# Two slot lists, one per choice, for the routed experts of a fused transformer kernel

### What is the reference?

```python
x = x + 0.5 * moe(layernorm(x))          # stage m1
x = x + attention(layernorm(x))          # stage z, 16 heads, causal
x = x + 0.5 * moe(layernorm(x))          # stage m2
...                                      # an fp4 MLP, a second attention, the fp4 MLP again

def moe(xf):                             # 8 routed experts, top 2, and 2 shared ones, hidden 256
    shared = sum(ffn(xf, sw1[i], sw2[i], sw3[i]) for i in range(2))
    logits = xf @ router_w.T + expert_bias
    rw, sel = jax.lax.top_k(logits, 2)
    rw = softmax(rw)
    combine = einsum('tk,tke->te', rw, one_hot(sel, 8))
    out = sum(combine[:, e, None] * ffn(xf, w1[e], w2[e], w3[e]) for e in range(8))
    return out + shared

def ffn(x, w1, w2, w3):
    return silu(x @ w1.T) * (x @ w3.T) @ w2.T
```

### What was edited?

The slots become two lists of 39 tiles each (32 for the tokens and 7 for the rounding of 8 experts), 78 tiles in 39 pairs and 20 quads. Counting, ordering, positions and owners are done once for each list; the first list does without gates (a column of ones), and its slots are loaded when the first 32 scatters have landed. The first list's results are loaded at quad 13 and added to X, scaled by the gate there, 4 tiles in each of the pairs 30 to 37; at the end only the second list's results are loaded and added. In the attention stage the value projections move from among the transposes to among the first maxima, TensorE gets matmuls without use (24 ahead of the transposes, 2 after each block), two memsets go to GpSimd and one behind the statistics, and ScalarE runs an extra small Sqrt.

```diff
-SLOT_TILES = 72
+
+LIST_TILES = NT + E_ROUTED - 1
+SLOT_TILES = 2 * LIST_TILES
 SLOTS = SLOT_TILES * P
 ROW = D + 2
-QUADS = SLOT_TILES // QT
+QUADS = -(-SLOT_TILES // QT)
...
+def keep_busy(nc, C, bank, n):
+
+
+    for _ in range(n):
+        nc.tensor.matmul(bank, C["identb"][:, :], C["after_query"][:, :], start=True, stop=True, skip_group_check=True)
...
+    tiles_of = lambda q: min(QT, SLOT_TILES - q * QT)
+    held = lambda u: sum(tiles_of(q) for q in range(u, QUADS, RING))
+    landed = lambda u, n: 16 * (turn * held(u) + min(QT * n, held(u)))
...
+                def load_back(k):
+
+                    for part in range(PARTS):
+                        c = slice(part * NT * D // PARTS, (part + 1) * NT * D // PARTS)
+                        sp.dma_start(YB[k][:, c], y_dram[k * TOKENS:(k + 1) * TOKENS, :].rearrange("(p t) c -> p (t c)", p=P)[:, c]).then_inc(back[k][part], 16)
                 sp.wait_ge(sent1, SENT)
-                sp.wait_ge(sent2, SENT)
                 for q in range(QUADS):
+                    if q == LIST_TILES // QT:
+
+                        sp.wait_ge(sent2, SENT)
                     if q >= RING:
 
                         sp.wait_ge(y_sent[q % RING], landed(q % RING, q // RING))
-                    sp.dma_start(xq[q % RING][:, :, :], xs_dram[q * W:(q + 1) * W, :].rearrange("(j p) c -> p j c", p=P)).then_inc(xq_loaded[q % RING], 16)
+                    if q == LIST_TILES // QT + RING:
+                        load_back(0)
+                    rows_of = xs_dram[q * W:q * W + tiles_of(q) * P, :]
+                    sp.dma_start(xq[q % RING][:, 0:tiles_of(q), :], rows_of.rearrange("(j p) c -> p j c", p=P)).then_inc(xq_loaded[q % RING], 16)
                 for u in range(RING):
...
+                load_back(1)
...
-                tag(0, g1)
+
+                g_.tensor_copy(XN[:, :, D:D + 1].bitcast(I32), ids[:, 0, :].unsqueeze(2)).then_inc(tagged, 1)
+                g_.memset(XN[:, :, D + 1:D + 2], 1.0).then_inc(tagged, 1)
+                pool.wait_ge(tagged, 2)
                 pool.wait_ge(xn_ready, NT)
                 pool.wait_ge(padded, 16)
                 pool.wait_ge(dest_ready, 1)
                 send(0, sent1)
                 pool.wait_ge(sent1, SENT)
-                tag(1, g2)
+                g_.tensor_copy(XN[:, :, D:D + 1].bitcast(I32), ids[:, 1, :].unsqueeze(2)).then_inc(tagged, 1)
+                pool.wait_ge(gates_ready, 2)
+                g_.tensor_copy(XN[:, :, D + 1:D + 2], g2[:, :].unsqueeze(2)).then_inc(tagged, 1)
+                pool.wait_ge(tagged, 4)
                 pool.wait_ge(dest_ready, 2)
                 send(1, sent2)
...
-                    if n == 0:
-
-                        pe.wait_ge(counted, 1)
+                    if n in (0, COUNT2):
+
+                        k = 1 if n else 0
+                        pe.wait_ge(counted, k + 1)
                         pe.wait_ge(ones_set, 1)
                         pe.wait_ge(tables_loaded, 64)
-                        cv = cnt[:, :, :].rearrange("p t e -> p (t e)")
+                        cv = (one1, one2)[k][:, :, :].rearrange("p t e -> p (t e)")
...
-                pe.wait_ge(owners_ready, 1)
+                pe.wait_ge(owners_ready, 2)
...
-                    if n == 3:
+                    if n == GATES_AT:
...
+                def order(k, hidden_at):
+
+
+                    dve.wait_ge(summed, k + 1)
+                    st.done(v.tensor_copy(tot[:, :, :], pm[:, 0:NT * 8].rearrange("p (t e) -> p e t", e=8)))
+                    st.done(v.tensor_tensor_scan(incl[:, :], restart[:, :], tot[:, :, :].rearrange("p e t -> p (e t)"), 0.0, ALU.mult, ALU.add))
+                    iv = incl[:, :].rearrange("p (e t) -> p e t", e=8)
+                    st.count(v.tensor_tensor(pos[:, :, :], iv, tot[:, :, :], ALU.subtract))
+                    st.done(v.tensor_scalar(tiles[:, :], iv[:, :, NT - 1], 1.0 / P, 0.5 - 0.5 / P, ALU.mult, ALU.add))
+                    shared_hidden(hidden_at)
+                    st.done(v.tensor_scalar(tiles[:, :], tiles[:, :], ROUND, None, ALU.add))
+                    st.done(v.tensor_scalar(tiles[:, :], tiles[:, :], ROUND, float(P), ALU.subtract, ALU.mult))
+                    st.done(v.tensor_tensor_scan(cum[:, :], ones[:, 0:8], tiles[:, :], 0.0, ALU.mult, ALU.add))
+                    st.count(v.tensor_tensor(base[:, :], cum[:, :], tiles[:, :], ALU.subtract))
+                    st.done(v.tensor_tensor(pos[:, :, :], pos[:, :, :], pm[:, NT * 8:2 * NT * 8].rearrange("p (t e) -> p e t", e=8), ALU.add))
+                    st.done(v.tensor_tensor(pos[:, :, :], pos[:, :, :], base[:, :].unsqueeze(2).to_broadcast([P, 8, NT]), ALU.add))
 
                 def position(one, p, k):
 
 
                     st.done(v.tensor_tensor(one[:, :, :], one[:, :, :], pos[:, :, :].rearrange("p e t -> p t e"), ALU.mult))
                     st.done(v.tensor_reduce(p[:, :], one[:, :, :], AX.X, ALU.add))
-                    v.tensor_copy(dest[:, k, :], p[:, :]).then_inc(dest_ready, 1)
+                    v.tensor_scalar(dest[:, k, :], p[:, :], float(k * LIST_TILES * P), None, ALU.add).then_inc(dest_ready, 1)
+
+                def owners(k, hidden_at):
+
+                    st.done(v.tensor_tensor(below[:, :, :], cum[0:1, :].unsqueeze(1).to_broadcast([1, LIST_TILES, 8]),
+                                            slot_ids[:, :].unsqueeze(2).to_broadcast([1, LIST_TILES, 8]), ALU.is_le))
+                    st.done(v.tensor_reduce(owner[:, :], below[:, :, :], AX.X, ALU.add))
+                    shared_hidden(hidden_at)
+                    v.tensor_scalar(own[:, k * LIST_TILES:(k + 1) * LIST_TILES], owner[:, :], float(E_ROUTED - 1), None, ALU.min).then_inc(owners_ready, 1)
...
-                largest(L, m1, one1)
+                largest(L, m1, one1, 0)
+                shared_hidden(0)
                 st.done(v.tensor_scalar(L2[:, :, :], one1[:, :, :], -BIG, None, ALU.mult))
                 st.done(v.tensor_tensor(L2[:, :, :], L2[:, :, :], L[:, :, :], ALU.add))
-                shared_hidden(0)
-                largest(L2, m2, one2)
-                v.tensor_tensor(cnt[:, :, :], one1[:, :, :], one2[:, :, :], ALU.add).then_inc(counted, 1)
-                v.tensor_tensor(dif[:, :], m2[:, :], m1[:, :], ALU.subtract).then_inc(gap_ready, 1)
...
+                order(0, 2)
                 shared_hidden(3)
                 position(one1, p1, 0)
+                owners(0, 4)
+                largest(L2, m2, one2, 1)
+                shared_hidden(5)
+                v.tensor_tensor(dif[:, :], m2[:, :], m1[:, :], ALU.subtract).then_inc(gap_ready, 1)
+                shared_hidden(6)
+                order(1, 7)
+                add_back(0)
+                shared_hidden(8)
+                position(one2, p2, 1)
                 dve.wait_ge(exp_ready, 1)
                 st.done(v.tensor_scalar(den[:, :], ex[:, :], 2.0, 2.0, ALU.mult, ALU.add))
                 st.done(v.reciprocal(g1[:, :], den[:, :]))
                 v.tensor_tensor(g2[:, :], g1[:, :], ex[:, :], ALU.mult).then_inc(gates_ready, 2)
...
+                shared_hidden(9)
+                owners(1, 10)
+                add_back(1)
+                for n in range(11, ND):
                     shared_hidden(n)
                     if n % NCHUNK == 2:
...
+                    if ADD_FIRST <= r < ADD_FIRST + NT // QT:
+
+                        i = r - ADD_FIRST
+                        dve.wait_ge(back[0][i * QT * PARTS // NT], 16)
+                        for t in range(i * QT, (i + 1) * QT):
+                            c = slice(t * D, (t + 1) * D)
+                            v.scalar_tensor_tensor(X[:, c], YB[0][:, c], g1[:, t:t + 1], X[:, c], ALU.mult, ALU.add).then_inc(first_added, 1)
+                dve.wait_ge(first_added, NT)
                 for part in range(PARTS + 1):
                     if part < PARTS:
                         c = slice(part * NT * D // PARTS, (part + 1) * NT * D // PARTS)
-                        dve.wait_ge(back[part], 32)
-                        v.tensor_tensor(YB[0][:, c], YB[0][:, c], YB[1][:, c], ALU.add).then_inc(added, 1)
+                        dve.wait_ge(back[1][part], 16)
+                        v.tensor_tensor(X[:, c], X[:, c], YB[1][:, c], ALU.add).then_inc(added, 1)
                     if part:
 
-                        dve.wait_ge(added, 2 * part)
+                        dve.wait_ge(added, part)
                         for t in range((part - 1) * NT // PARTS, part * NT // PARTS):
                             measure(nc, C, t)
-                    if part < PARTS:
-                        dve.wait_ge(added, 2 * part + 1)
-                        v.tensor_tensor(X[:, c], X[:, c], YB[0][:, c], ALU.add).then_inc(added, 1)
...
+                keep_busy(nc, C, pM[1][:, :], 24)
                 pe.wait_ge(w_low, 1)
-                turn_rows(0)
-                for w in range(1, NW):
+                for w in range(NW):
                     turn_rows(w)
```

(68 more changed lines are left out.)

### What did one profiled run look like?

One profiled execution on the slowest core, in us unless ns is written; L12 is line 12 of the kernel. 1 busy time (PEld: TensorE's weight loads), 2 busy tenths in 40 slices (PEclk: granted clock), 3 DMA queues, 4 the chain that ended last, 5 costly groups with the idle time before them and its releaser, 6 DMA issues. The chain is left out here.

```text
span 2261.3 us, 30819 instructions
## 1 busy us (share of the span) xinstructions
PE 1722.1 (76%) x10482; PEld 1199.4 (53%) x10529; DVE 1315.8 (58%) x2471; ACT 855.1 (38%) x1319; POOL 785.9 (35%) x775
## 2 busy tenths in 40 slices
PE   3629882898889898898846398815758999999575
PEld 3416772544444444444443167713545888888354
DVE  5303445666666666666353034448988666664696
ACT  2103441255555555555521033303322434344332
POOL 2550551435335334433125514512321333334132
PEclk9859995799999999999958699957968999999798
DMA  5110222000000000000041102220010000000000
GB/s 199 37 58 3 75 68 95 1 1 1 1 1 1 1 1 1 1 1 1 1 159 38 57 7 67 69 94 0 0 39 1 2 0 0 0 0 1 1 0 38
DMA packets 36309, 63.14 MB, mean 28 GB/s; under 512 B 7556, under 2 KB 27972, under 8 KB 35140
## 3 DMA queue, kind: packets, MB, share of 16 engines
q1 hardware_dynamic: 27492, 43.70, 5.9%
q0 software_dynamic: 8704, 17.97, 2.4%
HBM read 41.60 MB, written 29.64 MB: 32 GB/s over the span
## 5 line engine op out<-in xcount | busy, mean ns | idle before, releaser
L1732 DVE TENSOR_REDUCE z_parts<-z_pM 128x4 f32<-128x512 f32 x576 | 378.0, 687 | 220.0 <-PE z_pM L1470 159.9
L1649 ACT ACTIVATE z_Pr<-z_pE 128x1024 f32<-128x1024 f32 (+3 forms) x384 | 305.6, 811 | 248.9 <-PE z_pE L1497 246.8
L1470 PE MATMUL z_pM<-z_K,z_Q 128*128 128x512 f32 x576 | 238.6, 453 | 15.8 <-DVE z_parts L1732 6.9
L1838 POOL TENSOR_SCALAR z_K<-z_K,k_headmask 128x512 fp32r<-128x512 f32 x124 | 191.5, 1564 | 126.1 <-DVE z_K L1722 126.1
L1497 PE MATMUL z_pE<-z_Q,z_K 128*128 128x512 f32 (+3 forms) x768 | 231.6, 384 | 0.9 <-ACT z_Pr L1649 0.6
L1329 POOL TENSOR_TENSOR a_pm<-a_Pn,k_mask 128x512 f32<-128x512 f32 x128 | 132.2, 1057 | 271.7 <-PE a_pT L1167 153.5
L415 POOL DMA_INDIRECT slot_results<-m_yq,m_xq x144 | 137.8, 957 | 253.3 <-ACT m_yq L597 223.1
L1497 PEld LDWEIGHTS z_pE<-z_Q,z_K 128*128 128x128 f32 x768 | 130.0, 190 | 135.1 <-issue 91.3
L1845 POOL TENSOR_SCALAR_AFFINE_SELECT z_Pr<-z_Pr 128x512 f32<-128x512 f32 x128 | 81.2, 635 | 327.4 <-ACT z_Pr L1649 327.4
L442 PE MATMUL m_po<-m_h,s_w 128*128 128x512 f32 x128 | 75.4, 674 | 121.0 <-issue 77.0
L1510 PE MATMUL z_pO<-z_Pr,z_V 128*9 128x512 f32 (+3 forms) x1536 | 159.7, 488 | 9.6 <-ACT z_oT L1635 9.4
(11 more groups left out here) (281 smaller groups left out, 3782.6 us busy)
## 6 DMA issues: line engine op xcount, KB each, us to landing
slot_rows<-in_c_pad SPq DMA_DIRECT2D x2, 4680.0 KB, 22.3
m_xq<-slot_rows SPq DMA_DIRECT2D x36, 260.0 KB
m_raw<-in_gu SPq DMA_DIRECT2D x2, 2048.0 KB, 8.6
m_XN<-slot_results SPq DMA_DIRECT2D x8, 512.0 KB, 6.7
m_raw<-slot_results SPq DMA_DIRECT2D x8, 512.0 KB, 7.4
slot_results<-m_yq,m_xq POOLq DMA_INDIRECT x144
k_X<-in_x SPq DMA_DIRECT2D x1, 2048.0 KB, 7.4
s_w<-in_w SPq DMA_DIRECT2D x2, 1024.0 KB, 10.0
```

Source lines behind the costliest of these rows:

```text
L1470: last = mm(pM[n % 2][:, :].rearrange("p (h k) -> p h k", h=4), Q[G % RING][:, qt * P:(qt + 1) * P], K[G % RING][:, :, kb * P:(kb + 1) * P ...
L1649: a.activation(Pr[j % 4][:, h0:h0 + 2, lo:512], pE[e % 2][:, :, lo:512], ACT.Exp, scale=DH0 ** -0.5).then_inc(exp_done, 1)
L1732: v.tensor_reduce(parts[:, qt, kb, :], pM[n % 2][:, :].rearrange("p (h k) -> p h k", h=4), AX.X, ALU.max).then_inc(maxed, 1)
L1838: g_.tensor_scalar(K[G % RING][:, h, c], K4[:, c].bitcast(F32), headmask[:, h:h + 1], None, ALU.mult).then_inc(k_masked, 1)
```

### How long did it take before?

| what | value |
|---|---|
| time, median of 3 runs | 2260.29 us |
| profiled execution, its own time | 2263.0 us, span 2261.3 us |
| busy in the span: TensorE, VectorE, ScalarE, GpSimd | 76%, 58%, 38%, 35% |
| GpSimd's 64 scatters, stage m1 (start of the first, of the last) | 72.71, 154.28 us |
| the same, stage m2 | 1200.34, 1282.01 us |
| scatters of results, m1 (first, last) | 221.48, 346.35 us |
| granted TensorE clock, 70 to 170 us (m1, shared chunks) | 0.64 |
| granted clock, 235 to 320 us (m1, slot tiles), TensorE busy | 0.99, 75.88 of 85 us |
| granted clock, 382 to 400 us (z, transposes and values) | 0.50 |
| VectorE for a block of 512 tokens in z, 382 to 400 us: norm, rest | 1.11, 0.69 us |
| granted clock, 412 to 430 us (z, first maxima), TensorE, VectorE busy | 0.59, 12.82 and 13.38 of 18 us |

### What happened to the run time?

The kernel now needs 0.92% more time.

The change makes the kernel slower: 2281.64 us (median of 10 runs, 2269.09 to 2290.97) against 2261.08 us for the kernel before (10 runs, 2253.93 to 2266.3) on the same chip. The ratio is 1.0092, with a 95% interval from 1.0068 to 1.0116. That is 20.6 us more, where 4 us more was forecast. The profiled execution of the changed kernel took 2282.2 us.

The account below looks back on a forecast made before the run. It took TensorE's shared chunks, held by stalls, to bound the slots' start, and TensorE at clock 0.50 the attention transposes. +7.5 us per mixture stage, +15 for two, and -11 in attention gave +4: 2264 us, range 2236 to 2286.

Parts of the forecast that it names:

- the sign: Whole kernel: slower by 4 us in total; chances slower 0.40, faster 0.32, within 0.3% 0.28.
- Loading the first list early starts nothing earlier.: Mixture stage: last scatter issued at 154.28 us, but shared chunks ahead in TensorE's order end only after 204.28 us.
- The stalls stay.: Mixture stage, while the scatter runs: stalls of up to 21 us hold the shared chunks and stay, with 64 scatters still.
- The loads ahead of quad 13 and the additions to X in eight pairs: Mixture stage: four result loads ahead of quad 13's load, plus 1.0 us of additions per pair, estimated at +5 us.
- Three more pairs: Each mixture stage: three added pairs at 3.48 us, from a quad's 6.96 us, add 10.4 us.
- The scatter starts 2 us earlier, as the first list needs no gates: Each mixture stage: the scatter starts some 2 us earlier without gates for the first list, -2 us.
- One addition less and half the loads at the end: End of each mixture stage: one of two 1.23 us additions in four parts and half of the loads go, -6 us.
- The attention stage: Transposes about 10 us less, some 3 us for useless matmuls, first maxima maybe 4 us less: sum -11 us.
- The rival: Slot stretches: three more pairs per stage make the loss, quad 13's wait costs nothing extra; within 4 us of 2281.6; no chance given.

### Why the direction was right and the size was not

The forecast was 4 us slower (2264 us, range 2236 to 2286), and the kernel came out 20.6 us slower, at 2281.64 us. The main cause of this size is where the first list's results are loaded: four loads of 512 KB stand ahead of the slot load of quad 13 in one queue, TensorE needs that load next in its order, and it stood idle for 7.0 us in the first mixture stage and 8.5 us in the second, with the granted clock at 0.54 after the first of these waits. Those quads took 9.2 and 10.2 us over the usual 7. On a third chip, with each of the four loads put behind a quad's slot load and nothing else changed, the kernel took 2260.37 us beside 2274.82 us for the changed one and 2258.09 us for the one before: 14.5 of the 16.7 us lost there. The six more pairs of tiles cost about as much (15.7 us, below), but they were in the forecast, and the gains at the ends of the stages and in the attention stage pay for them.

That the sign came out right is in part luck. The forecast of +4 us (0.2%) was the small difference of terms of 4 to 21 us, some of which were off in opposite directions, and the chance given to "slower" was 0.40, the largest of three. The measured time is 4 us inside the upper end of the range, for which no term had been worked out.

Point by point:

- *Loading the first list early starts nothing earlier.* Right. The first load of slots was issued at 114.74 us, and TensorE took up the first slot at 208.73 us, since the shared chunks are ahead of it in its program order and ended at the same time as before (VectorE's last product for them starts at 204.64 against 204.28 us). The overlap that the change was built on doesn't take place.
- *The stalls stay.* Right: 21.02 us against 21.04 us for the longest on VectorE, both while the scatter runs, and 68.7 against 69.7 us for all of 5 us and more. What causes them stays open; no run touched them.
- *The loads ahead of quad 13 and the additions to X in eight pairs: +5 us per stage, 10 us in all.* This is the step that failed by its size. The mechanism was named, but the 5 us was an estimate without a working, and the place of the loads alone measured 14.5 us (quad 13's wait shows as 9.2 and 10.2 us in one trace). The changed kernel's trace shows what it comes to: 2 MB at the 301 GB/s of that stretch are 7 us of DMA time, and TensorE wanted quad 13's slots 3.25 us after the loads ahead of them began to be issued (298.64 against 295.39 us). After the wait the clock fell to 0.54, which cost some 2 us more. The additions show no price of their own: with the loads behind, the two slot stretches are 273.8 us in the trace against 257.7 us before, 16.1 us more, about what six pairs cost, though such stretches differ by some 9 us between traces.
- *Three more pairs: +10.4 us per stage.* Too high. Eight more pairs, put alone into the kernel before, cost 21.0 us, 2.62 us each and not 3.48: about 7.9 us per stage for the change's three.
- *The scatter starts 2 us earlier, as the first list needs no gates: -2 us per stage.* The saving failed. From each stage's start to its first scatter of token rows it is 0.2 us less in the first stage (72.53 against 72.71 us) and 1.8 us less in the second (59.95 against 61.77 us). But the first result comes no sooner: 0.4 us later in the first stage and 2.0 us later in the second. The shared chunks, which TensorE has to finish first, did not end sooner.
- *One addition less and half the loads at the end: -6 us per stage.* Right: 17.44 us against 23.58 us from the last scatter to the last measuring in the first stage.
- *The attention stage: -11 us.* The total is near, by parts that miss in opposite directions. That part alone, in the kernel before, gave 8.3 us (2245.31 against 2253.59 us; 5.9 to 11.0 by the interval). In the traces the preparation and the transposes take 10.9 us less where the forecast had 7 (10 less 3 for the matmuls without use), but the first pass of maxima took 4.1 us longer where 4 us less was expected. The clock did not stay up there: TensorE waited 3.12 us, until 433.14 us, for what VectorE does behind one cast that took 3.38 us (last section), and then the granted clock fell to 0.50. The rows of TensorE and of two stretches (length, busy time of each engine, granted clock, DMA share, GB/s) of the changed kernel:

```profile
433.14 0.47 PE L1526 MATMUL z_pX<-z_Q,k_identr 128*128 128x512 f32 x1 [3.12 <-DVE z_mw L1796]
```

```profile
420.00:435.00 15.00, 10.88 (x59) 7.74 (x58) 13.64 (x18) 4.19 (x7) 11.97 (x3) 0.98 0.00 1
435.00:447.00 12.00, 11.64 (x39) 8.80 (x39) 5.62 (x10) 1.88 (x3) 0.19 (x1) 0.50 0.00 0
```

Added up by what was measured: 14.5 us for the loads' place (third chip) and 15.7 us for the six pairs (worked out from the price of eight), less 11.5 us at the ends of the stages (from the traces) and 8.3 us in the attention stage. That makes 10.4 us, where the loss is 16.7 us on the third chip and 20.6 us on the first. The other 6 to 10 us aren't isolated. In the traces the first results come 2.4 us later in the two stages together, and the slot stretches grew by 35.4 us where loads and pairs explain 30.2; but such stretches differ by that much between traces of the same code (132.84 and 124.09 us for the second stage's, in two kernels that have it as it was).

The rival, that the pairs alone make the loss and the wait at quad 13 only takes time which would be waited elsewhere, is refuted by the kernel with the loads behind: it has all 39 pairs and is at 1.0016 (0.9997 to 1.0035) of the kernel before on the third chip and 1.0037 (1.0024 to 1.0050) on the second. It also says that the change without its fault gains nothing.

### What carries over to other kernels?

A bulk load that nobody waits for yet must not be queued in one piece ahead of a small load that the bottleneck engine takes up next: put it behind, in pieces, one behind each small load. Here four pieces of 512 KB, one behind each 260 KB load, brought back 14.5 us. Another issuing engine was only part of a way out: issued together from ScalarE's queue, the four loads still left the kernel 8.7 us slower than in pieces. And before work is split so that half of it can start early, read what the bottleneck engine does at that time: here TensorE, which works in its program order, was busy with something else until 94 us after the early half could be loaded, and couldn't use it.

### What did the runs show of the hardware?

**The price of a gap in TensorE's clock.** The wait of 7.0 us in the first mixture stage was followed by 8 us at a granted clock of 0.54, where a product of 512 columns took 0.63 us in place of 0.39. With the loads behind the slot loads the gap didn't arise, and the clock stayed at 1.00. In the attention stage TensorE waited for 3.12 us, until 433.14 us, and the granted clock from 435 to 447 us was 0.50, though TensorE was busy for 11.64 of these 12 us.

**Order in a queue.** A 260 KB load issued 1.8 us behind 2 MB in the same queue was waited for until 305.62 us, 8.4 us after its issue at 297.19 us. The Trainium skill, "DMA: Bandwidth & Descriptors", section "Queues, rings and completion order", says that each DMA engine consumes a ring's descriptors in their order; this case's trace agrees. It doesn't show that the order alone makes the wait: a slot load issued from SyncE's queue 0.04 us behind the same four loads from ScalarE's was waited for too, until 5.55 us after its issue (311.00 to 316.55 us).

**A cast held by GpSimd.** VectorE's cast of 16 columns in the first maxima took 0.18 us at 461.49 us, but 3.38 us in the first half of the pass. The timelines of VectorE and of GpSimd of the changed kernel:

```profile
429.39 3.38 DVE L1794 CAST z_mw<-z_m 128x16 fp32r<-128x16 f32 x1
...
461.49 0.18 DVE L1794 CAST z_mw<-z_m 128x16 fp32r<-128x16 f32 x1
```

```profile
423.83 8.90 POOL L1907 TENSOR_TENSOR k_X<-k_X,s_bo 128x4096 f32<-128x4096 f32 x1
```

The long cast ends at 429.39 + 3.38 = 432.77 us, and GpSimd's 8.90 us addition at 432.73 us. Before the change the same two end at 424.95 and 424.90 us, after a cast of 1.91 us. In all eight traces of this case the cast ends 0.03 to 0.05 us behind that addition. The Trainium skill, "SBUF — State Buffer", section "SBUF: two separate sides", says that VectorE and GpSimd share a pair of ports as an exclusive lock: of GpSimd's operation and a VectorE operation that is in a two-port mode or has two inputs in SBUF, the one which comes second stands until the other's whole instruction is done. The traces agree with that, and show that the wait counts as busy time of the cast; whether this cast is in a two-port mode, no row shows. No run took GpSimd's addition away, so what the pass of maxima would take without it is open.
